# First feed-forward with capacity routing: split-operand products issued during the threshold search, outputs held unscaled; roped attention's k stacks and context set one stage earlier

## The diff under test

A function of its own, `capacity_ffn`, takes the place of `ffn` for the first feed-forward. The down weights and the hidden tiles are split in high and low parts, and a down product becomes three matmuls of 256 columns that serve both experts of a group. The hidden tile is rounded by ScalarE and its low part made by GpSimd. The outputs are copied by ScalarE from their bank, unscaled, into one of nine slots (three of them in the place of the down weights), from which VectorE multiplies by the gate and adds. So down products are issued during the search, one search matmul behind each token tile. The bias term is one product per chunk with a block-diagonal bias matrix of 128 x 2048, loaded at the stage's start. The k stacks and the context tiles of roped attention are allocated one stage earlier; the ternary feed-forward's DMA queue loads the first two contexts and writes ones into rows 24 to 127 of the k stacks, in the place of five memsets on VectorE.

```diff
+@dataclass
+class Context:
+
+    ct: object
+    loaded: list
+    k_set: object
...
                     if u < RING:
                         sp.wait_ge(q_cleared, u + 1)
-                        sp.wait_ge(k_cleared, u + 1)
+                        sp.wait_ge(context.k_set, 16 * RING)
...
-                load_ctx(0)
-                load_ctx(1)
...
-                v.memset(KS[:, 0].bitcast(F32), 1.0).then_inc(k_cleared, 1)
...
-                v.memset(KS[:, 1].bitcast(F32), 1.0).then_inc(k_cleared, 1)
...
-                v.memset(KS[:, 2].bitcast(F32), 1.0).then_inc(k_cleared, 1)
...
-                        if t == 0 and h in (3, 6):
-                            v.memset(KS[:, 2 + h // 3].bitcast(F32), 1.0).then_inc(k_cleared, 1)
...
-    AHEAD = 10 if rule == "experts" else 1
-    HR = AHEAD + 1
...
+    PAIR = GROUP0 * D
+    HSLOTS, HRING, OWN_SLOTS, SLOTS = 4, 2 * FT, 6, 9
+    K = [(q, g) for q in range(NC) for g in range(GROUPS)]
...
-        ht = sb("ht", [P, HR, FT, CH * P])
...
+        w2h = sb("w2h", [P, E * FP], F32R)
+        w2l = sb("w2l", [P, E * FP], F32R)
+        xh = sb("xh", [P, NC, CT], F32R)
+        xl = sb("xl", [P, NC, CT], F32R)
+        hs = sb("hs", [P, HSLOTS, CT])
+        hh = sb("hh", [P, HRING, CT], F32R)
+        hl = sb("hl", [P, HRING, CT], F32R)
+        y = sb("y", [P, OWN_SLOTS, CH, GROUP0, D])
+        bias = sb("bias", [P, NT * D])
...
+        def output(k):
+
+            s = k % SLOTS
+            if s < OWN_SLOTS:
+                return y[:, s, :, :, :]
+            size = CH * PAIR
+            part = w["W2"][:, (s - OWN_SLOTS) * size:(s - OWN_SLOTS + 1) * size]
+            return part.rearrange("p (t e d) -> p t e d", t=CH, e=GROUP0)
+
...
+            @block.sync
+            def _(sp):
+                sp.dma_start(bias[:], c.a["F0_b2"]).then_inc(bias_in, 16)
...
+            @block.gpsimd
+            def _(g):
+                def x_low(q):
+                    g.wait_ge(xh_ready, q + 1)
+                    g.tensor_tensor(xl[:, q, :], tokens(q), xh[:, q, :].bitcast(F32), ALU.subtract).then_inc(xl_ready, 1)
+
+                def down_low(n):
+                    g.wait_ge(w2h_ready, n + 1)
+                    g.tensor_tensor(w2l[:, down_cols(n)], w["W2"][:, down_cols(n)], w2h[:, down_cols(n)].bitcast(F32),
+                                    ALU.subtract).then_inc(w2l_ready, 1)
+
+                def hidden_low(k):
+                    need(g, y_ready, 2 * (k - 1))
+                    for f in range(FT):
+                        n = k * FT + f
+                        g.wait_ge(hh_ready, n + 1)
+                        g.tensor_tensor(hl[:, n % HRING, :], hs[:, n % HSLOTS, :], hh[:, n % HRING, :].bitcast(F32),
+                                        ALU.subtract).then_inc(hl_ready, 1)
+
...
+                x_low(0)
+                x_low(1)
+                down_low(0)
+                for k in range(len(K)):
+                    hidden_low(k)
+                    if k + 1 < GROUPS:
+                        down_low(k + 1)
+                    if k in (3, 4):
+                        x_low(k - 1)
+                    if k == 5:
+                        c.clear_spent(g)
+                    if 9 <= k <= 12:
+                        roots(k - 9)
+                    if k == 14:
+                        roots(4)
+                        roots(5)
+                roots(6)
+                roots(7)
...
+                searched = [0]
+
+                def search_next():
+
+                    k = searched[0]
+                    searched[0] += 1
+                    if k <= BITS:
+                        pe.wait_ge(search_step, 2 * k + 1)
+                        pe.matmul(LB[:, 0:1], w["same_expert"], cnt[:], start=True, stop=True).then_inc(pe_step, 1)
+                    elif k == BITS + 1:
+                        pe.wait_ge(search_step, 2 * BITS + 3)
+                        pe.matmul(LB[:, 0:1], w["earlier_tile"], cum[:, P - 1:P], start=True, stop=True).then_inc(pe_step, 1)
+                    elif k == BITS + 2:
+                        pe.wait_ge(search_step, 2 * BITS + 4)
+                        pe.transpose(GB[:, 0:P], msk[:], c.ident[:]).then_inc(pe_step, 1)
+                    elif k in (BITS + 3, BITS + 4):
+                        biases(k - BITS - 3)
+                    elif k in (BITS + 9, BITS + 10):
+                        biases(k - BITS - 7)
+
+                def biases(q):
+                    if q == 0:
+                        pe.wait_ge(bias_in, 16)
+                        pe.wait_ge(gates_ready, 1)
+                    need(pe, bias_added, q - 1)
+                    pe.matmul(BB[q % 2][:, :], msk[:], bias[:, q * CT:(q + 1) * CT], start=True,
+                              stop=True).then_inc(bias_ready, 1)
+
...
+                def down(k, t):
+                    q, g = K[k]
+                    j = 2 * k + t // 2
+                    if t == 0:
+                        pe.wait_ge(hl_ready, (k + 1) * FT)
+                        pe.wait_ge(w2l_ready, min(k, GROUPS - 1) + 1)
+                    if t % 2 == 0:
+                        need(pe, held, j - 1)
+                    o = YB[j % 2][:, (t % 2) * PAIR:(t % 2 + 1) * PAIR]
+                    for f in range(FT):
+                        high, low = (x[:, (k * FT + f) % HRING, t * P:(t + 1) * P] for x in (hh, hl))
+                        part = slice((g * FT + f) * PAIR, (g * FT + f + 1) * PAIR)
+                        pe.matmul(o, high, w2h[:, part], start=(f == 0), stop=False)
+                        pe.matmul(o, low, w2h[:, part], start=False, stop=False)
+                        m = pe.matmul(o, high, w2l[:, part], start=False, stop=(f == FT - 1))
+                    if t % 2 == 1:
...
                 m.then_inc(lg_ready, 1)
-                if rule == "experts":
-                    pe.wait_ge(step, STEPS_TO_PROBS)
-                    pe.transpose(GB[:, 0:P], pr[:].rearrange("p t e -> p (t e)"), c.ident[:]).then_inc(pe_step, 1)
-                    for k in range(BITS + 1):
-                        pe.wait_ge(search_step, 2 * k + 1)
-                        pe.matmul(LB[:, 0:1], w["same_expert"], cnt[:], start=True, stop=True).then_inc(pe_step, 1)
-                        if k < AHEAD * FT:
-                            up(k // FT, k % FT)
-                    pe.wait_ge(search_step, 2 * BITS + 3)
-                    pe.matmul(LB[:, 0:1], w["earlier_tile"], cum[:, P - 1:P], start=True, stop=True).then_inc(pe_step, 1)
-                    pe.wait_ge(search_step, 2 * BITS + 4)
-                    pe.transpose(GB[:, 0:P], msk[:], c.ident[:]).then_inc(pe_step, 1)
-
-                def down(k, e):
-                    q, g = K[k]
-                    n = k * per_group + e
-                    x = g * per_group + e
-                    if e == 0:
-                        pe.wait_ge(h_ready, (k + 1) * FT)
-                    need(pe, added, 4 * (n - 1))
+                for f in range(FT):
+                    up(0, f)
+                pe.wait_ge(step, STEPS_TO_PROBS)
+                pe.transpose(GB[:, 0:P], pr[:].rearrange("p t e -> p (t e)"), c.ident[:]).then_inc(pe_step, 1)
+                for k in range(len(K)):
+                    if k + 1 < len(K):
+                        for f in range(FT):
+                            up(k + 1, f)
+                            if k == 0 or f == 1:
+                                search_next()
+                    if k == 0:
+                        search_next()
+                        search_next()
                     for t in range(CH):
-                        for f in range(FT):
-                            m = pe.matmul(YB[n % 2][:, t * D:(t + 1) * D], ht[:, k % HR, f, t * P:(t + 1) * P],
-                                          w["W2"][:, (x * FT + f) * D:(x * FT + f + 1) * D],
-                                          start=(f == 0), stop=(f == FT - 1))
-                    m.then_inc(y_ready, 1)
-
-                def biases(q):
-
-                    if q == 0:
-                        pe.wait_ge(gates_ready, 1)
-                    for t in range(CH):
-                        m = pe.transpose(GB[0:E, t * P:(t + 1) * P], gates[:, CH * q + t, :], c.ident[:])
-                    m.then_inc(gT_ready, 1)
-                    pe.wait_ge(gT_copied, q + 1)
-                    need(pe, bias_added, q)
-                    for t in range(CH):
-                        m = pe.matmul(LB[:, t * D:(t + 1) * D], gT[:, CH * q + t, :], w["b2"], start=True, stop=True)
-                    m.then_inc(bias_ready, 1)
-
-                def turn_ln(q):
-                    pe.wait_ge(xn_ready, CH * (q + 1))
-                    if w["b2"] is not None:
-                        pe.wait_ge(bias_added, NC)
-                    need(pe, xnT_ready, q)
-                    for t in range(CH):
-                        m = pe.transpose(LB[:, t * P:(t + 1) * P], xn[:, t, :], c.ident[:])
-                    m.then_inc(xT_ready, 1)
-
```

(184 more changed lines are left out.)

272 lines of the change are left out of this document (110 added, 162 removed).

## The computation

```python
x = x + jnp.tanh(g_xattn[0]) * _L0_xattn_ref(...)          # banded attention, 16 heads of 8
x = x + jnp.tanh(g_ffn[0]) * _L0_ffn_ref(_layernorm(x), ...)
x = x + jnp.tanh(g_xattn[1]) * _L1_xattn_ref(...)          # wide attention
x = x + jnp.tanh(g_ffn[1]) * _L1_ffn_ref(...)              # ternary weights
x = x + jnp.tanh(g_xattn[2]) * _L2_xattn_ref(...)          # roped attention
...
def _L0_ffn_ref(x, Wr, br, W_up, b_up, W_down, b_down):    # E = 8, GS = 2, NG = 4, F = 341
    k = n_tok // E                                         # 2048 / 8 = 256 tokens an expert
    xf = x.reshape(n_tok, h)
    logits = xf @ Wr + br
    Sm = jax.nn.softmax(logits, axis=-1)
    G_t, idx_t = jax.lax.top_k(Sm.T, k)                    # each expert takes its best 256 tokens
    G = G_t.T
    idx = idx_t.T
    tokens = xf[idx]
    group = jnp.arange(E) // GS                            # two experts share one W_up
    mid = jax.nn.silu(jnp.einsum('keh,ehf->kef', tokens, W_up[group]) + b_up[group])
    out = jnp.einsum('kef,efh->keh', mid, W_down) + b_down
    y = jnp.zeros_like(xf).at[idx].add(G[..., None] * out)
    return y.reshape(b, s, h)
```

## The kernel as it stood

| | before |
|---|---|
| device time, median of 3 runs | 1454.33 us (1453.04 to 1456.66) |
| profiled execution, its own time / span | 1452.2 us / 1450.5 us |
| TensorE matmul busy | 1231.9 us (85%) |
| VectorE busy | 978.0 us (67%) |
| ScalarE busy | 750.0 us (52%) |
| GpSimd busy | 591.3 us (41%) |
| mean granted TensorE clock | 0.914 |

### Its profile

One profiled execution on the slowest core, in us unless ns is written; L12 is line 12 of the kernel. 1 busy time (PEld: TensorE's weight loads), 2 busy tenths in 40 slices (PEclk: granted clock), 3 DMA queues, 4 the chain that ended last, 5 costly groups with the idle time before them and its releaser, 6 DMA issues. The chain is left out here.

```text
span 1450.5 us, 28541 instructions
## 1 busy us (share of the span) xinstructions
PE 1231.9 (85%) x8948; PEld 1005.6 (69%) x8948; DVE 978.0 (67%) x3048; ACT 750.0 (52%) x1777; POOL 591.3 (41%) x993
## 2 busy tenths in 40 slices
PE   3899978999499999999766888964948899789998
PEld 2677755799388888887655666744937777568886
DVE  5788744356487777776557877843338887587776
ACT  1356634110387777776421554542314556468886
POOL 7477820011155555554561011126055778522122
PEclk9999969899699999999886999976967999799999
DMA  3654173000375556653005643101136641052110
GB/s 70 105 78 58 20 214 108 0 2 1 82 187 149 148 148 150 150 140 80 1 14 79 97 84 48 30 12 45 35 68 119 110 58 27 1 82 73 51 44 15
DMA packets 97002, 108.21 MB, mean 75 GB/s; under 512 B 12872, under 2 KB 76488, under 8 KB 96856
## 3 DMA queue, kind: packets, MB, share of 16 engines
q1 hardware_dynamic: 95096, 102.79, 33.6%
q0 software_dynamic: 1760, 3.61, 1.2%
HBM read 31.42 MB, written 12.58 MB: 30 GB/s over the span
## 5 line engine op out<-in xcount | busy, mean ns | idle before, releaser
L2875 POOL TENSOR_SCALAR L_pn<-L_pn,L_rs 128x256 f32<-128x256 f32 x128 | 138.6, 1083 | 139.2 <-DVE L_rs L2893 135.5
L484 ACT ACTIVATE L_pt<-bank 128x384 f32<-128x384 f32 x256 | 122.4, 492 | 70.4 <-PE bank L354 68.7
L2828 ACT ACTIVATE L_pn<-bank,L_nm 128x256 f32<-128x256 f32 x256 | 119.9, 477 | 33.5 <-DVE L_nm L2923 32.8
L588 POOL TENSOR_SCALAR_AFFINE_SELECT L_pt<-L_pt 128x254 f32<-128x254 f32 x256 | 105.9, 414 | 75.6 <-ACT L_pt L484 74.1
L343 PE MATMUL bank<-L_k_stack,L_q_stack 128*128 128x192 f32 x512 | 123.0, 329 | 9.1 <-DVE L_mx L653 9.1
L2226 DVE TENSOR_TENSOR F_hl<-F_hs,F_hh 128x512 fp32r<-128x512 f32 x128 | 102.2, 824 | 35.9 <-ACT F_hh L2162 35.7
L2923 DVE TENSOR_REDUCE L_nm<-bank 128x2 f32<-128x512 f32 x128 | 87.9, 687 | 29.6 <-PE bank L2698 29.6
L594 POOL TENSOR_SCALAR_AFFINE_SELECT L_pt<-L_pt 128x254 f32<-128x254 f32 x256 | 106.0, 415 | 0.0
L1255 DVE TENSOR_REDUCE L_mx<-bank 128x2 f32<-128x512 f32 x128 | 85.1, 680 | 29.3 <-PE bank L955 28.6
L343 PEld LDWEIGHTS bank<-L_k_stack,L_q_stack 128*128 128x128 f32 x512 | 91.0, 208 | 14.7 <-DVE L_mx L653 12.4
L354 PE MATMUL bank<-L_q_stack,L_k_stack 128*128 128x192 f32 x512 | 99.0, 278 | 2.3 <-DMA L_q_stack<-L_sh 1.9
(11 more groups left out here) (458 smaller groups left out, 3480.6 us busy)
## 6 DMA issues: line engine op xcount, KB each, us to landing
L_stack<-L_parts SPq DMA_DIRECT2D x128, 192.0 KB, 3.1
L_stack<-L_parts SPq DMA_DIRECT2D x128, 128.0 KB, 3.0
L_q_stack<-L_parts SPq DMA_DIRECT2D x144, 64.0 KB
L_k_stack<-L_parts SPq DMA_DIRECT2D x144, 64.0 KB
expert_rows<-zrow SPq DMA_DIRECT2D x8, 1024.0 KB, 9.7
F_gb<-gate_rows SPq DMA_DIRECT2D x32, 256.0 KB, 4.0
L_ct<-in_ctxT SPq DMA_DIRECT2D x32, 128.0 KB, 4.5
place_middle<-in_F_W SPq DMA_DIRECT2D x16, 256.0 KB, 5.5
```

What stands on the lines that cost most here:

```text
L484: act.activation(pt[:, n % PR, :, :], src, ACT.Exp, scale=scale).then_inc(p_ready, 1)
L588: g.affine_select(out=far, in_=far, compare_op=ALU.is_ge, fill=0.0, base=-1, pattern=[[WINDOW, TPB], [-1, P - 1]], channel_multiplier=1).t ...
L2828: act.activation(pn[:, n % 4, t, :], NPS[n % 2][:, t * S:(t + 1) * S], ACT.Exp, bias=nm[:, n % 4, t:t + 1], accum_out=sm[:, n % 4, t:t + 1 ...
L2875: g.tensor_scalar(pn[:, n % 4, 0, :], pn[:, n % 4, 0, :], rs[:, n % 4, 0:1], None, ALU.mult).then_inc(norm0_ready, 1)
```

## Timing with the edit

Run time stayed within half a per cent, down by 0.38%.

The changed kernel takes 1447.88 us (median of 12 runs, 1443.27 to 1452.63) against 1453.83 us before (12 runs, 1449.55 to 1462.14): a ratio of 0.9962, 95% interval 0.9945 to 0.9978. About 46 us were forecast and 6 came.

A forecast was written before the change was run, and what follows sets the result against it. TensorE was taken to bind, just: from 205 us, 12, 37 and 62 us end the down products near 316, 47 us earlier; 5 us allowed for fill, copy and clock, 4 us from roped attention: 46 us, so 1408 us, range 1390 to 1430.

The forecast's parts named there:

- The search is about 49 us long and starts the down products at once: First feed-forward: nine search steps in k = 0, about 12 us, then five steps k with five searches each, 37 us.
- VectorE's gated adds of 36.0 us wait for the gates and catch up: First feed-forward: VectorE's 36.0 us of gated adds wait for the gates and catch up later.
- GpSimd needs 4.5 us a step, less than TensorE's 6.2, so it does not bind: First feed-forward: three GpSimd subtractions of 1.5 us a step, plus about 25 us of other work in all; TensorE binds.
- TensorE binds at 6.2 us a step, and the last down product ends near 316 us: First feed-forward: 2.1 us up plus 4.1 us down a step; ten free steps take 62 us; end 316 instead of 363.6.
- The strongest way to end slower: First feed-forward: GpSimd's subtraction takes 3 us beside VectorE, stage ends about 380 us, kernel about 1458 us; slower overall 0.04.
- Roped attention gains 4 us: Start of roped attention: about 3 us of TensorE's 3.67 us context wait goes, and some VectorE memsets; 4 us together.

## Looking back

### Why the prediction was wrong

The main cause: in the new first feed-forward GpSimd's 48 subtractions of the hidden tile (61.7 us) run beside VectorE, and VectorE's instructions that read two SBUF tensors, and its float32 scalings from SBUF to SBUF, wait for them; VectorE is then late with the layer norms, on which GpSimd's queue waits ahead of its next subtraction, on which TensorE waits. With the subtraction cut to 8 columns the changed kernel took 1424.3 instead of 1447.9 us; with six of the eight rounds of roots left out, 1433.4; with both, 1412.5. In the first feed-forward 42 us less had been forecast, and its stage took 187.9 us before and 189.0 after; with both edits it took 157.3. So these two account for 31.7 of the 43 us that are missing in that stage, and about 11 us are left. The total of 1408 us was missed by only 39.9 us because the roped part, measured alone, gave about 5 us more than forecast, which was luck.

That the first edit takes away VectorE's holds, and not only a busy GpSimd, shows in two ways. With the roots left out no engine waited for the low part of the hidden tile any more, and cutting the subtraction then still gave 20.9 us. And in the trace of the changed kernel 35 of VectorE's instructions start inside one of GpSimd's subtractions (of hidden tile, tokens or down weights); each of them ends 0.01 to 0.15 us behind that subtraction's end, 34.2 us later in all than by their usual durations.

The steps of the prediction, in short, and what became of each:

- **The search is about 49 us long and starts the down products at once.** It had been put at 12 us for the nine search steps of the first step k and 37 us for the rest; from the first count to the last it took 57.2 us, from 40.9 before. The step between two bits held a VectorE instruction of one column that took 159 ns before and 575 ns in the mean after, 16.7 us in all instead of 4.6; and VectorE's wait for the count's matmul rose from 15.4 to 19.8 us. 12.1 + 4.4 = 16.5 of the 16.3 us. The second term is most likely the queueing behind down products, which was foreseen: with the subtraction narrowed 19.0 us of the wait stayed. The hold was not foreseen. That it is GpSimd's doing was shown on the kernel before: with 24 subtractions of GpSimd's on unused tiles during the search, and no product moved, the search grew from 40.9 to 54.9 us and the kernel by 0.8% (0.38% to 1.23%). Of these 14.0 us, 11.0 lie in VectorE's two instructions with two SBUF operands; the other 3.0 are a longer wait for TensorE, whose granted clock was also lower there (0.65 against 0.93). The counting instruction, which reads one SBUF tensor and a per-partition value, kept its 346 ns.

- **VectorE's gated adds of 36.0 us wait for the gates and catch up.** This step failed. The 36.0 us had been read where the add took its product from a PSUM bank and GpSimd was almost idle. From the held outputs both tensors come from SBUF, and GpSimd is busy: 48.8 us. The 32 normalisations went from 8.8 (4.4 + 4.4) to 18.8 us. With the 12.1 us of the search that is 34.9 us more of VectorE. The gates come at 268.7 us, and VectorE does not catch up behind them: from 268 to 376 us it is busy 80.2 us of 108, and for 10.0 us of the rest its normalisations wait for transposes that stand in TensorE's queue behind late down products. With the narrow subtraction the adds were back at 346 ns at the median and at most 361, and the stage took 163.9 instead of 189.0 us.

- **GpSimd needs 4.5 us a step, less than TensorE's 6.2, so it does not bind.** This step failed too. The size was right (its pass took 1.3 us, under the 1.5 used, and its other work 23.7 us where about 25 had been put, of which the rows named for it showed 5.9), the conclusion was not. Busy time says nothing of the order of its queue: the roots of each layer norm wait for VectorE, 45.8 us in eight waits, and six of them stand ahead of a subtraction. TensorE lost 20.6 us so, 8.2 of them in one wait at the last step. Leaving six rounds of roots out brought the last down product 22.0 us closer to the start of the stage (148.2 us behind it instead of 170.2), but the kernel gained only 14.5 us, as VectorE came next: it was busy 39.3 of the 40 us from 300 to 340.

- **TensorE binds at 6.2 us a step, and the last down product ends near 316 us.** Its price was right: at a granted clock of 1.00 neighbouring split products of 256 columns start 0.12 us apart and those of 512 columns 0.23 us (the 0.23 had been read between a 512-column product and a product of another kind behind it). With both causes taken away TensorE was full from 260 to 320 us, and the ten steps behind the search took 65.2 us (from the first up product of the seventh step at 261.5 us to the last down products at 326.7), where 62 had been forecast. The rest of the gap of 10.7 us lies ahead of them: the steps that hold the search ended at 261.5 us, not at 254 (205 + 12 + 37). In the changed kernel they ended at 270.1, and the ten steps took 92.7 us.

- **The strongest way to end slower: GpSimd's subtraction takes 3 us beside VectorE, 1458 us.** The right pair of engines, the wrong loser; that 1447.9 us lies nearer to this number than to 1408 does not bear it out. The subtraction kept 1257 to 1453 ns; VectorE's instruction, which comes to find GpSimd in a pass, waited for its end, up to 1796 ns for a 128 x 1 operation. The Trainium skill, "SBUF — State Buffer", section "SBUF: two separate sides", says that GpSimd and VectorE share one pair of ports as an exclusive lock for a whole instruction, which a VectorE instruction with two SBUF inputs or in a two-port mode needs, and that the loser fully blocks. For GpSimd's subtractions the trace agrees: the bit-combining instruction took 0.16 us with GpSimd idle and 1.27 us inside a pass of 1.25, while VectorE's read of the count from its PSUM bank kept 0.16 us inside such a pass. For GpSimd's roots (128 x 4 elements, 1.0 to 1.25 us) it does not: 22 gated adds with both tensors in SBUF started inside one and took 0.34 to 0.35 us. By that rule the loser is whoever comes second, and a stream of long passes makes that mostly the short instruction. GpSimd can lose too: with the roots left out one of its 48 subtractions took 2326 ns, beside five gated adds.

- **Roped attention gains 4 us.** Under-sized: alone this part gave 8.7 us (0.9934, 0.9916 to 0.9951). TensorE's idle time in front of the first projection fell from 3.67 to 0.87 us, about as forecast, but only 1.3 to 2.6 us of it arrived: from the first product of the ternary feed-forward to that projection it took 56.0 us before and 53.4 to 54.7 us in the five traces with the change in it, so the ternary feed-forward itself got up to 1.5 us longer. The larger term is five memsets on VectorE of 1.76 us each, 8.8 us, for which only about 1 us had been counted. One stood at the start of roped attention, one between two batches' splits, one right before the first score maxima, on which TensorE waits (1.84 us, and 0.36 without it), and two between them. The 29th score product starts 34.5 us behind the first projection with the memsets and 30.1 to 30.4 us in the five traces without, so that 4.1 to 4.4 us of them are seen to arrive. With the 2.6 us in front of the projection that leaves 2 us of the 8.7 whose place is not shown.

- The sum of it: the roped part gave 8.7 us and the whole change 5.9 (0.9962, 0.9945 to 0.9978). The intervals touch, so that the new first feed-forward is worth between nothing and a loss of a few microseconds, in place of a gain of 42. The traces show no loss in it: its stage took 187.9 us before, 189.3 with the same first feed-forward and only the roped part changed, and 189.0 after.

What stays open: of the 10.7 us by which the down products still ended late with both causes taken away, 7.5 lie in the steps of the search and 3.2 in the ten steps behind it. In the search five bit-combining instructions were still held by GpSimd's passes over the down weights and the tokens, 5.7 us in all; the rest was not followed up. Nor is it shown what the lower granted clock, 0.76 from 320 to 360 us, costs by itself in the changed kernel.

### What to carry to other kernels

Price a VectorE instruction where its operands will lie and with what GpSimd will be doing then: moving an operand from PSUM to SBUF beside a busy GpSimd raised a gated add here from 0.28 us to 0.38 us in the mean (36.0 and 48.8 us for 128, of which 14 were held), and made a one-column instruction of a serial chain 3.6 times as long. An engine with time to spare is no spare engine if its queue holds a wait for the slowest one ahead of the fast one's supplies: walk its queue in order. When work moves out of the shadow of a serial search, ask what else will run in that shadow.

### What the runs showed of the hardware

- A VectorE instruction of 128 x 1 elements that read two SBUF tensors took up to 1796 ns beside GpSimd, as long as GpSimd's 128 x 768 subtraction (1836 ns in the mean), and 159 ns without it. A float32 scaling from SBUF to SBUF with one tensor operand was held too (333 to 1315 ns), while the counting form, also with one SBUF tensor operand, kept 345 to 349 ns, and one-column reads from a PSUM bank kept 157 to 160 ns; 10 and 12 of these 30 started inside a GpSimd pass.
- GpSimd's roots of 128 x 4 elements (1.0 to 1.25 us) held nothing: 22 gated adds with two SBUF tensors started inside one and took 0.34 to 0.35 us.
- GpSimd was hardly slowed by VectorE in the changed kernel: 1257 to 1453 ns for 128 x 512. With the roots left out one pass of 48, which five gated adds overlapped, took 2326 ns.
- The granted clock of TensorE was 1.00 at 240 to 320 us of the changed kernel, also in the last 20 us of these, in which it was busy for 14.1, and 0.76 at 320 to 360 us, with idle stretches of 5.3, 6.2 and 8.2 us that ended at 320.3, 335.0 and 357.0 us. It was 0.50, the lower of its two levels (1.2 of 2.4 GHz), at 335 to 340 us, right behind the second of these, and 0.94 at 340 to 345 us.
